# Grouped attention in a decoder kernel: scores 15 instead of 19 steps behind the items, query norms in two pieces, squares summed by head on ScalarE

## The edit

LAG goes from 19 to 15. The square of an item becomes four instructions, one for each head, that also sum (accum_out) straight into the norm's tile; VectorE's reduce of the squares goes. The query factors of a batch are made in two pieces: that of the first four heads after two query items, that of the other twelve after all eight.

```diff
-    LAG = 19
+    LAG = 15
...
             def square_item(n):
-                r = roped(n)[1]
+                b, r, kt, t, hg = roped(n)
                 nc.scalar.wait_ge(copied, n + 1)
                 if r >= 1:
-                    nc.scalar.wait_ge(reduced, r)
-                nc.scalar.activation(sq[:, :], x[r % 2][:, :], ACT.Square).then_inc(squared, 1)
+                    nc.scalar.wait_ge(squared, r)
+                if kt == 0 and b >= 2:
+                    nc.scalar.wait_ge(scaled, 4 * (b - 1))
+                if t == 0 and hg == 0 and b >= 2:
+                    nc.scalar.wait_ge(biased, 16 * (b - 1))
+                for h in range(4):
+                    to = rk[b % 2][:, kt, h:h + 1] if kt is not None else rq[b % 2][:, t, 4 * hg + h:4 * hg + h + 1]
+                    last = nc.scalar.activation(sq[:, h * P:h * P + P], x[r % 2][:, h * P:h * P + P], ACT.Square, accum_out=to)
+                last.then_inc(squared, 1)
...
                     if s % 16 == 6 and s < N:
-                        act.wait_ge(mean, 2 * (s // 16) + 1)
+                        act.wait_ge(mean, 3 * (s // 16) + 1)
                         nc.scalar.activation(rk[s // 16 % 2][:], rk[s // 16 % 2][:], ACT.Sqrt).then_inc(root, 1)
+                    if s % 16 == 13 and s < N:
+                        r = rq[s // 16 % 2][:, :, 0:4]
+                        act.wait_ge(mean, 3 * (s // 16) + 2)
+                        nc.scalar.activation(r, r, ACT.Sqrt).then_inc(root, 1)
                     if s % 16 == 2 and 16 < s < N + 16:
                         b = s // 16 - 1
-                        act.wait_ge(mean, 2 * b + 2)
-                        nc.scalar.activation(rq[b % 2][:], rq[b % 2][:], ACT.Sqrt).then_inc(root, 1)
+                        r = rq[b % 2][:, :, 4:16]
+                        act.wait_ge(mean, 3 * b + 3)
+                        nc.scalar.activation(r, r, ACT.Sqrt).then_inc(root, 1)
...
-                    dve.wait_ge(squared, r + 1)
-                    if b >= 2 and n % 16 == 8:
-
-                        dve.wait_ge(exped, 32 * (b - 1))
-                    dst = rk[b % 2][:, kt, :] if kt is not None else rq[b % 2][:, t, 4 * hg:4 * hg + 4]
-                    nc.vector.tensor_reduce(dst, heads(sq), AX.X, ALU.add).then_inc(reduced, 1)
...
                 def mean_square(x, count):
-                    dve.wait_ge(reduced, count)
-                    nc.vector.tensor_scalar(x[:], x[:], 1.0 / 128, 1e-6, ALU.mult, ALU.add).then_inc(mean, 1)
+                    dve.wait_ge(squared, count)
+                    nc.vector.tensor_scalar(x, x, 1.0 / 128, 1e-6, ALU.mult, ALU.add).then_inc(mean, 1)
+
+                def query_scale(x, count):
+                    dve.wait_ge(root, count)
+                    link(nc.vector.reciprocal(x, x))
+                    link(nc.vector.tensor_scalar(x, x, SCALE, None, ALU.mult))
...
+                    if j == 14 and s < N:
+                        query_scale(rq[b % 2][:, :, 0:4], 3 * b + 2)
                     if j == 3 and 16 < s < N + 16:
-
-                        r = rq[(b - 1) % 2]
-                        dve.wait_ge(root, 2 * b)
-                        link(nc.vector.reciprocal(r[:], r[:]))
-                        link(nc.vector.tensor_scalar(r[:], r[:], SCALE, None, ALU.mult))
+                        query_scale(rq[(b - 1) % 2][:, :, 4:16], 3 * b)
...
+                    if j == 12 and s < N:
+                        mean_square(rq[b % 2][:, :, 0:4], 12 * b + 6)
                     if j == 1 and 16 < s < N + 16:
-                        mean_square(rq[(b - 1) % 2], 12 * b)
+                        mean_square(rq[(b - 1) % 2][:, :, 4:16], 12 * b)
```

More of the change, by code:

```diff
@@ L611, in turned_item @@
             return n if 0 <= n < N else None
-        with stage(g, "gq_proj gq_copied gq_weighted gq_sine gq_cosine gq_squared gq_reduced gq_rotated gq_mean "
+        with stage(g, "gq_proj gq_copied gq_weighted gq_sine gq_cosine gq_squared gq_rotated gq_mean "
                       "gq_root gq_scaled gq_item_turned gq_item_stored gq_chain gq_scored gq_max gq_bias gq_exp "
@@ L616, in gqa @@
                       "gq_lower gq_made") as (
-                block, proj, copied, weighted, sine, cosine, squared, reduced, rotated, mean, root, scaled,
+                block, proj, copied, weighted, sine, cosine, squared, rotated, mean, root, scaled,
                 item_turned, item_stored, chain, scored, maxed, biased, exped, recip, normed, turned, evac_a,
@@ L874, in _ @@
                     if j == 5 and s < N:
-                        mean_square(rk[b % 2], 12 * b + 4)
+                        mean_square(rk[b % 2][:], 12 * b + 4)
+                    if j == 12 and s < N:
+                        mean_square(rq[b % 2][:, :, 0:4], 12 * b + 6)
                     if j == 1 and 16 < s < N + 16:
-                        mean_square(rq[(b - 1) % 2], 12 * b)
+                        mean_square(rq[(b - 1) % 2][:, :, 4:16], 12 * b)
                     if 7 <= j < 11 and s < N:
@@ L880, in _ @@
                         if kt == 0:
-                            dve.wait_ge(root, 2 * b + 1)
+                            dve.wait_ge(root, 3 * b + 1)
                             link(nc.vector.reciprocal(rk[b % 2][:], rk[b % 2][:]))
```

## The program it belongs to

```python
q = _rms_norm((draft_hidden @ Wq.T).reshape(bsz, draft_len, H, HD), q_norm_w)
k = _rms_norm((kv_in @ Wk.T).reshape(bsz, total_len, KVH, HD), k_norm_w)
v = (kv_in @ Wv.T).reshape(bsz, total_len, KVH, HD)
q, k = _rope(q, draft_position_ids), _rope(k, full_position_ids)
# _rms_norm(x, w): w * x * rsqrt(mean(x * x, axis=-1) + 1e-6), over the 128 numbers of a head
scores = einsum('bhqd,bhkd->bhqk', q, repeat(k, 4)) * SCALE
attn = einsum('bhqk,bhkd->bhqd', softmax(scores), repeat(v, 4))
return attn.reshape(bsz, draft_len, H * HD) @ Wo.T
```

## Where the time went without the edit

| | |
|---|---|
| time before, median of 3 runs | 1808.68 us (1806.48 to 1812.26) |
| profiled execution, its own time | 1811.86 us |
| span of the profiled execution | 1810.0 us |
| TensorE busy, share of the span | 1517.5 us (84%) |
| VectorE busy | 1311.1 us (72%) |
| ScalarE busy | 1036.3 us (57%) |
| GpSimd busy | 582.7 us (32%) |
| first item projected | 140.3 us |
| first scores | 196.9 us |
| last item projected | 516.2 us |
| last residual sum of this attention | 631.4 us |

### One profiled run, no edit

How to read it: one execution, slowest core, us unless ns; L and a number is a source line. 1 busy time by engine, 2 the same in 40 slices (tenths; PEclk the granted TensorE clock), 3 DMA queues, 4 the chain that set the end, 5 groups by cost and what they waited for, 6 DMA issues and landing times. The chain is left out here.

```text
span 1810.0 us, 26507 instructions
## 1 busy us (share of the span) xinstructions
PE 1517.5 (84%) x9125; PEld 922.6 (51%) x9125; DVE 1311.1 (72%) x2660; ACT 1036.3 (57%) x2067; POOL 582.7 (32%) x511
## 2 busy tenths in 40 slices
PE   7958899999999999789879879874999888547935
PEld 3643466666677764476763346752222345235613
DVE  3766867677676545799968659638999867775787
ACT  2113556556564424699947758526998833616835
POOL 0205543132220000699835030014991000334530
PEclk9979999999999989899999889996555579867958
DMA  5000000000000011011126340026999910010000
GB/s 229 27 5 30 1 0 1 1 1 1 1 1 1 1 49 42 25 59 48 36 53 110 70 93 2 27 104 151 179 182 182 181 35 1 7 69 25 2 1 24
DMA packets 213684, 93.05 MB, mean 51 GB/s; under 512 B 205968, under 2 KB 206992, under 8 KB 211888
## 3 DMA queue, kind: packets, MB, share of 16 engines
q1 hardware_dynamic: 213408, 90.97, 22.4%
q10 hardware_dynamic: 144, 0.40, 0.1%
HBM read 39.36 MB, written 1.11 MB: 22 GB/s over the span
## 5 line engine op out<-in xcount | busy, mean ns | idle before, releaser
L1090 POOL TENSOR_TENSOR ss_u<-dx,b_rows 128x512 f32<-128x512 f32 x128 | 158.1, 1329 | 219.6 <-POOLq L195 215.7
L786 ACT ACTIVATE gq_p<-gq_s,gq_bias,gq_rq 128x512 f32<-128x512 f32 x128 | 98.5, 773 | 119.3 <-DVE gq_bias L856 119.2
L2234 ACT ACTIVATE qc_p<-qc_s,qc_bias,sq 128x1024 int16<-128x1024 f32 x128 | 154.1, 1204 | 18.9 <-DVE qc_bias L2200 7.3
L719 POOL TENSOR_TENSOR gq_xw<-gq_x,weights 128x512 f32<-128x512 f32 x48 | 67.9, 1414 | 294.8 <-ACT gq_x L746 294.1
L2198 DVE TENSOR_REDUCE qc_mx<-qc_s 128x1 f32<-128x1024 f32 x128 | 155.5, 1215 | 3.9 <-PE qc_s L2133 3.7
L1194 DVE TENSOR_TENSOR_SCAN ss_h<-ss_decay,ss_u 128x512 f32<-128x512 f32 x128 | 153.0, 1218 | 3.5 <-PE ss_ht L1132 0.7
L2133 PE MATMUL qc_s<-kT,qT 64*128 64x512 bf16 x256 | 130.8, 617 | 11.5 <-ACT qc_p L2234 6.7
L654 PE MATMUL gq_s<-gq_KT,gq_QT 128*128 128x512 f32 x256 | 122.0, 599 | 3.6 <-ACT gq_p L786 3.6
L676 PE MATMUL gq_o<-gq_pT,gq_V 128*128 128x256 f32 x512 | 121.2, 379 | 1.4 <-DVE gq_pT L890 1.4
L853 DVE TENSOR_REDUCE gq_mx<-gq_s 128x1 f32<-128x512 f32 x128 | 88.2, 691 | 43.9 <-PE gq_s L654 43.5
L890 DVE COPY gq_pT<-gq_t 128x512 f32<-128x512 f32 x64 | 44.3, 692 | 86.6 <-PE gq_t L664 86.6
(11 more groups left out here) (631 smaller groups left out, 3716.6 us busy)
## 6 DMA issues: line engine op xcount, KB each, us to landing
b_rows<-b_rows SPq DMA_DIRECT2D x16, 512.0 KB, 3.7
weights<-in_weights SPq DMA_DIRECT2D x1, 6152.0 KB, 18.3
weights<-in_weights SPq DMA_DIRECT2D x1, 5248.0 KB, 17.1
weights<-in_weights SPq DMA_DIRECT2D x1, 3072.0 KB, 10.2
weights<-in_weights SPq DMA_DIRECT2D x2, 1155.0 KB, 6.2
weights<-in_weights SPq DMA_DIRECT2D x1, 2156.0 KB, 7.4
qc_pT<-qc_p SPq DMA_TRANSPOSE x128, 3.3
weights<-in_weights SPq DMA_DIRECT2D x1, 1410.0 KB, 9.0
```

Of the source, the lines that this page charges most:

```text
L786: nc.scalar.activation(pr[c % 2][:, t, :], sc[t][:, :], ACT.Exp, bias=bias[:, c, t:t + 1], scale=rq[b % 2][:, t, u:u + 1], accum_out=sm[:, ...
L1090: nc.gpsimd.tensor_tensor(u_in[i % 3][:, :], dx[:, m, hf * HT:hf * HT + HT], rows.rows[c % 2][:, n % rows.NEACH, :], ALU.mult).then_inc(in ...
L2234: nc.scalar.activation(pi[i % R][:, :], sc[i % 3][:, :], ACT.Exp, bias=bias[:, i:i + 1], scale=sq[:, t, h:h + 1], accum_out=sm[:, i:i + 1] ...
```

## Timing with the edit

Faster: a run takes 0.54% less time than it did.

| | before | after |
|---|---|---|
| time, median of 6 runs each | 1807.58 us | 1798.22 us (1795.81 to 1800.15) |
| ratio, 95% interval | | 0.9946 (0.993 to 0.9963) |
| span of the profiled execution | 1810.0 us | 1798.3 us |

The change made the kernel about 0.5% faster: 9.4 us by the medians, 6.7 to 12.7 us by the interval. The traces place it better than the times do. The attention's stretch, from the first projection's start (140.33 us before, 142.25 us after) to the start of the last residual sum (631.36 and 625.15 us), went from 491.0 to 482.9 us: 8.1 us. The rest of the 11.7 us between the two spans lies ahead of this stretch and behind it, in code that is the same. Behind it the seven traces of this study have 1172.5 to 1178.6 us, and the kernel before has the longest.

The account below looks back on a forecast made before the run. TensorE was taken to bound full steps and the tail, so only the lead-in had time to give. Lag 4.5 us plus reduces 3.5 us made 8 us saved: 1801 us, 8 times in 10 between 1795 and 1807.

Parts of the forecast that it names:

- a full step belongs to TensorE: Full steps and tail: TensorE, busy for all of 107 us, sets the time; VectorE's lighter steps bring nothing there.
- The lag was put at 4.5 us: Lead-in: four steps, 13.8 us, go; TensorE's work in them costs 9.3 us in full steps; 4.5 us saved.
- The reduces were put at 3.5 us: Lead-in: reduces leave VectorE's turn, so seven query items before the first score come about 0.5 us sooner each: 3.5 us.
- ScalarE's extra work hides: Full steps: about 1 us more ScalarE work per item should hide in its 2.06 us idle before the exponential.
- The way to a slower kernel: ScalarE: 0.78 us per piece, 2.5 us more per item, paces lead-in, overruns full steps; about 1818 us; slower had 0.06.

## Looking back

### Why the prediction came out right, and where two of its terms did not

It forecast 1801 us in a range from 1795 to 1807; the kernel took 1798.2 us. The stretch from the attention's first projection to its last residual sum fell by 8.1 us, where the terms of the prediction added up to 8 us. That fit is in part luck: one term was 3.3 us too small, another 3.2 us too large.

**The main cause is the lag.** Four steps with items alone, in which TensorE idles, became steps that it fills. With 15 put back to 19 and everything else kept, the time was that of the kernel before (ratio 1.0001, interval 0.9987 to 1.0016). With one square per item and VectorE's sum of the squares (the reduce) put back and the lag left at 15, nearly all of the gain was there (0.9949, interval 0.9931 to 0.9967). The query norms in two pieces were in both runs. They brought nothing at a lag of 19, but they let the scores start at step 15: the first batch's one query factor in the kernel before is made in step 19 only.

**That a full step belongs to TensorE** held. It was busy for 107 of 107 us in the middle of the attention before and after, and from the second scores to the end of the attention the times agree within 0.1 us at either lag with and without the squares by head (426.7 us at 19, 433.7 us at 15). So the freed VectorE and the busier ScalarE changed nothing there.

**The lag was put at 4.5 us and brought 7.8** (8.3 us between the two kernels that square by head). The term was four lead-in steps of 3.44 us, 13.8 us, less 9.3 us for TensorE's work in them. Over the whole change the second scores, those of the second head, start 15.2 us sooner after the first projection (49.2 and 64.4 us). The 13.8 us are there, and most of the rest is a shorter way from the first scores to the second, 6.5 us instead of 7.7. From the second scores to the end the attention takes 7.1 us longer (433.7 and 426.7 us). That, not 9.3, is what the four more items in full steps came to. Each was priced at 2.3 us, TensorE's busy time per step of the lead-in. The scores of the kernel before show what an item really adds (a step with an item, a step without):

```profile
346.53 1.88 PE L654 MATMUL gq_s<-gq_KT,gq_QT 128*128 128x512 f32 x4
...
353.87 1.88 PE L654 MATMUL gq_s<-gq_KT,gq_QT 128*128 128x512 f32 x4
...
543.41 1.88 PE L654 MATMUL gq_s<-gq_KT,gq_QT 128*128 128x512 f32 x4
...
548.59 1.88 PE L654 MATMUL gq_s<-gq_KT,gq_QT 128*128 128x512 f32 x4
```

That is 7.34 us less 5.18 us, 2.16 us for an item and 8.6 us for four. Another 0.7 us is the clock: in the kernel before it had fallen after the wait ahead of the second scores, and with TensorE kept busy through that wait by 20 spare transposes this part took 426.0 us instead of 426.7. The last 0.9 us is turning of items that fits into two waits of TensorE for VectorE: that for the first scaled probabilities (0.99 us at lag 19 with the spare transposes, 0.57 us in the kernel after) and that for a residual sum near the end (0.93 us in the kernel before, 0.49 us after).

**The reduces were put at 3.5 us and brought 0.3.** This step of the prediction failed: seven query items were to come about 0.5 us sooner each, without the reduce of 0.68 us on VectorE. With the single square and the reduce put back the stretch took 483.2 us, without them 482.9. The prediction took time freed on VectorE for time of the item. But GpSimd's sine multiplies start 3.44 us apart with or without the reduce. In the kernel before, VectorE's first join starts 1.17 us after the sine multiply, behind the reduce, takes 0.90 us and ends 2.07 us after that multiply's start. In the kernel after it starts 0.69 us after it, takes 1.37 us and ends 2.06 us after it. A join that runs while GpSimd is idle takes 0.42 us. So the freed time became a longer join beside GpSimd. The page "SBUF — State Buffer" of the Trainium skill, section "Who interferes with whom", says that a VectorE instruction with two inputs in SBUF contends with a GpSimd instruction that reads SBUF. The trace agrees: 0.42 us alone, 0.90 and 1.37 us next to a multiply. What was left, projections that run ahead, ended in TensorE's wait for the first exponentials: with lag 19 and squares by head its first scores came 2.6 us sooner than before, its second scores at the same time (64.5 and 64.4 us).

**That ScalarE's extra work hides** held. The four pieces of a square start about 0.30 us apart, 1.2 us for an item where 1.6 were estimated and 0.63 were spent before. ScalarE got 38.3 us busier in all, and still sat idle 2.06 us before an exponential of a full step. The way to a slower kernel that the prediction named needed 0.78 us for each piece, and the pieces did not take that. The page "ScalarE: Activation LUTs", section "What ACT_TABLE_LOAD costs", of the Trainium skill gives 186 ns plus 0.833 ns for each column for an instruction with immediate scale and bias, by which an estimate for 128 columns is 293 ns. The trace agrees to 13 ns: a median of 306 ns for the 192 pieces.

### What to carry to other kernels

In a software pipeline the lag between two halves is worth the idle time of the engine that bounds the joined steps, taken from the steps where only one half runs: here 15.2 us sooner to the second scores for 7.1 us more work behind them. Price the lag by the time until the engine's steady flow begins, not until its first instruction, since an earlier start there can turn into a longer wait (here first scores 2.6 us sooner and second scores at the same time, at lag 19). Before counting the time that an engine is freed of, look at whether its next instruction shares something with the engine that really sets the pace.

### What the runs showed of the hardware that was not expected

TensorE's granted clock went with one wait, that for the first exponentials. After 3.65 us of idle time ahead of the second scores, in the kernel before, it was granted 0.56 of full speed over the next 3.3 us. After 4.00 us (lag 17) and 4.19 us (lag 15, with the square root for the first four heads one step later on ScalarE) it was 0.50 over 3.6 us, which is the lower of its two levels (1.2 of 2.4 GHz). After 2.46 us in the kernel after, and after 1.48 us in the kernel before with spare transposes, it was 1.00 over the 3.6 us after, and the same scores took 1.95 and 1.96 us instead of 3.40 to 3.75.

In both cases that can be compared, a fall cost the time lost at half speed less a wait that TensorE has without it. At lag 19 it cost 0.7 us: TensorE worked at 0.50 to 0.51 from 205.0 to 208.4 us, which loses some 1.7 us (an estimate from these two numbers), and without the fall it waited 0.99 us for VectorE's scaling of the first probabilities. At lag 15 with the root one step later it cost 1.8 us (435.5 us from the second scores on, against 433.7 us in the kernel after): TensorE worked at 0.50 from 192.3 to 197.0 us, which loses some 2.4 us, and without the fall that wait is 0.57 us. In the kernel after, ScalarE waits 1.89 us before that root and TensorE 1.79 us before its projection at 182.68 us. This looks like a loss, but it keeps the later wait short and the clock up.
